# DLRM tower on one core: a sixth one-hot field, another order of loads, and each tile's stages in sequence

## The diff under test

One more field of 1000 rows (25) is picked, and the picked fields start at position 13 instead of 14, so that 20 fields a tile are gathered. The tables of the picked fields are loaded on SyncE's queue behind w1 and w2 instead of on ScalarE's queue behind the ids. The dense inputs are loaded once V's matmuls are out of PSUM, into w2's room, and split after the products of tile 0. VectorE makes all masks before it turns tile 0. Three gathers of tile 1 instead of six stand ahead of the V gathers. TensorE and ScalarE do T, z and the top layers of one tile before T of the next.

```diff
-PICKED = (4, 6, 13, 14, 24)
-PICK0 = 14
+PICKED = (4, 6, 13, 14, 24, 25)
+PICK0 = HALF
-BEFORE_V = 6
-V_AFTER = ((), (0, 1), (2, 3), (4, 5), (6, 7, 8))
+BEFORE_V = 3
+V_AFTER = ((0, 1), (2, 3), (4, 5), (6, 7), (8,), ())
...
-        spare = scratch[:, 4 * HALF * H:2 * VN * H]
+        w2 = sb("w2", [P, F * H])
+        spare = w2[:, B:F * H]
...  SyncE
                 sp.dma_start(w2[:, cols], io["w2"][:, cols]).then_inc(w2_loaded[g], 16)
+            for i in range(n_pick):
+                sp.dma_start(table[:, i * SLICES:(i + 1) * SLICES, :],
+                             tables[PICK0 + i].rearrange("(p s) k -> p s k", s=SLICES)).then_inc(table_loaded, 16)
             sp.dma_start(idx1[:], io["idx1"]).then_inc(idx_loaded[1], 16)
             sp.dma_start(small_all[:], io["small"]).then_inc(small_loaded, 16)
-            for x, name in zip(dense, ("dense", "top1d")):
-                sp.dma_start(x, io[name]).then_inc(dense_loaded, 16)
...
             sp.dma_start(top_all, io["top"]).then_inc(top_loaded, 16)
+            sp.wait_ge(pre_free, PRE)
+            for x, name in zip(dense, ("dense", "top1d")):
+                sp.dma_start(x, io[name]).then_inc(dense_loaded, 16)
...  GpSimd
-            pool.wait_ge(dense_ready, 1)
...  VectorE (split_dense holds the lines that stood ahead of the masks)
-            make_hot(0)
-            make_hot(1)
-            turn(0, 0)
-            products(0, 0, 0)
-            make_hot(2)
-            products(0, 0, 1)
-            make_hot(3)
-            turn(0, 1)
-            make_hot(4)
-            turn(0, 2)
+            for i in range(n_pick):
+                make_hot(i)
+            for g in range(len(TURNS)):
+                turn(0, g)
             for h in range(2):
-                for g in range(1, 4):
+                for g in range(4):
                     products(0, g, h)
+            split_dense()
...  ScalarE
             act.dma_start(pids[:], io["pids"]).then_inc(pids_loaded, 16)
-            for i in range(n_pick):
-                act.dma_start(table[:, i * SLICES:(i + 1) * SLICES, :],
-                              tables[PICK0 + i].rearrange("(p s) k -> p s k", s=SLICES)).then_inc(table_loaded, 16)
...
             for n in range(TILES - 1):
-                take_t(n + 1, n - 1 if n else None)
+                take_t(n, n - 1 if n else None)
+                for h in range(2):
+                    fill_mov(n + 1, h, True)
                 take_z(n)
                 take_h1(n)
+                fill_mov(n + 1, 0, False)
                 take_h2(n)
+                fill_mov(n + 1, 1, False)
...  TensorE
-            make_t(0)
-            pe.wait_ge(dense_ready, 1)
-            pe.wait_ge(top_loaded, 16)
-            for n in range(TILES - 1):
-                make_t(n + 1, n - 1 if n else None)
+            for n in range(TILES):
+                make_t(n, n - 1 if n else None)
                 make_z(n)
                 mlp(n)
-            make_z(TILES - 1, TILES - 2)
-            mlp(TILES - 1)
             top3(TILES - 1)
```

More of the change, by code:

```diff
@@ L189, in build @@
         w1f = sb("w1f", [P, F * F])
-        w2 = sb("w2", [P, F * H])
         vidx = sb("vidx", [P, 4], I32)
@@ L419, in _ @@
             nc.vector.tensor_scalar(cin_bk[:], small["cin_b"], float(K), None, ALU.mult).then_inc(zw_ready, 1)
[L421 to L432, removed]
             def make_hot(i):
@@ L465, in products @@
                 dve.wait_ge(turned[(0, 0, 1, 2)[g]], n + 1)
-                if g > 0 and n == 0:
+                if g == 1 and n == 0:
                     dve.wait_ge(pick_ready, n_pick)
@@ L506, in products, with split_dense @@
                     rectangle(b_pairs + 57, 3, 19, 4, 23, 3).then_inc(prod_ready[h], 1)
-            make_hot(0)
-            make_hot(1)
-            turn(0, 0)
-            products(0, 0, 0)
-            make_hot(2)
-            products(0, 0, 1)
-            make_hot(3)
-            turn(0, 1)
-            make_hot(4)
-            turn(0, 2)
+            def split_dense():
+                dve.wait_ge(dense_loaded, 32)
+                for n, (x, hi, lo) in enumerate(zip(dense, high, part)):
+                    minus = small["minus"][:, 2 * n:2 * n + 2]
+                    for k in range(2):
+                        nc.vector.tensor_copy(hi, x).then_inc(split_step, 1)
+                        dve.wait_ge(split_step, 3 * n + 2 * k + 1)
+                        last = nc.vector.scalar_tensor_tensor(lo[:] if k else x, hi, minus[:, k:k + 1], x,
+                                                              ALU.mult, ALU.add)
+                        if k == 0:
+                            last.then_inc(split_step, 1)
+                            dve.wait_ge(split_step, 3 * n + 2)
+                last.then_inc(dense_ready, 1)
+            for i in range(n_pick):
+                make_hot(i)
+            for g in range(len(TURNS)):
+                turn(0, g)
             for h in range(2):
-                for g in range(1, 4):
+                for g in range(4):
                     products(0, g, h)
+            split_dense()
             dve.wait_ge(pre_free, PRE)
@@ L621, in take_h1 @@
             def take_h1(n):
+                if n == 0:
+                    act.wait_ge(top_loaded, 16)
                 for s in range(4):
@@ L664, in _ @@
                     take_v(v)
[L665 to L668, removed]
             for bk in range(4):
                 act.sem_inc(tps_free[bk], 1)
+            act.wait_ge(preset, 1)
             act.wait_ge(zw_ready, 3)
@@ L674, in _ @@
             for h in range(2):
+                fill_mov(0, h, True)
                 fill_mov(0, h, False)
[L676 to L682, removed]
-            for n in range(TILES - 1):
-                take_t(n + 1, n - 1 if n else None)
[L685 to L688, removed]
+            for n in range(TILES - 1):
+                take_t(n, n - 1 if n else None)
+                for h in range(2):
+                    fill_mov(n + 1, h, True)
                 take_z(n)
                 take_h1(n)
-                if more:
-                    fill_mov(n + 2, 0, False)
+                fill_mov(n + 1, 0, False)
                 take_h2(n)
-                if more:
-                    fill_mov(n + 2, 1, False)
-            take_y(TILES - 2)
+                fill_mov(n + 1, 1, False)
+            take_t(TILES - 1, TILES - 2)
             take_z(TILES - 1)
@@ L779, in make_t, with make_z @@
                             top3(before)
-            def make_z(n, before=None):
+            def make_z(n):
                 par = n % 2
@@ L789, in make_z @@
                         if c == 1 and n2 == Z1_AT:
-                            if before is not None:
-                                top3(before)
                             make_z1(n)
@@ L813, in mlp @@
             def mlp(n):
-                ahead = min(n + 2, TILES)
+                if n == 0:
+                    pe.wait_ge(dense_ready, 1)
+                    pe.wait_ge(top_loaded, 16)
                 for s in range(4):
-                    pe.wait_ge(tps_free[s], 4 * ahead + 1)
+                    pe.wait_ge(tps_free[s], 4 * n + 5)
                     nc.tensor.matmul(tps[s][:, 0:P], part[1][:, s * P:(s + 1) * P], part[0][:, n * P:(n + 1) * P],
```

## The program it belongs to

```python
e = stack([tbl_f[ids[:, f]] for f in range(26)], axis=1)        # (1024, 26, 32)
x1 = einsum("bik,bjk,hij->bhk", e, e, W1) + b1                   # W1 (128, 26, 26)
x2 = einsum("bik,bjk,hij->bhk", x1, e, W2) + b2                  # W2 (128, 128, 26)
z = concat([x1, x2], axis=1).sum(-1)                             # (1024, 256)
h = relu(concat([z, dense_ctx], axis=1) @ W_top1 + b_top1)       # (272, 512)
h = relu(h @ W_top2 + b_top2)                                    # (512, 256)
y = h @ W_top3                                                   # (256, 1)
```

## Baseline

| what | us |
|---|---|
| time, median of 3 runs (lowest, highest) | 310.53 (309.61, 314.65) |
| time of the profiled execution; its span | 308.5; 306.7 |
| TensorE busy / VectorE / ScalarE / GpSimd | 264.3 / 153.9 / 162.1 / 197.6 |
| the gathers of tiles 1 to 7 behind the V gathers (141): first start, landing of the last begins | 59.57, 259.84 |
| first T matmul of tiles 0, 1, 2 and 7 | 66.42, 91.34, 119.63, 264.20 |
| first z matmul of tile 7 | 290.87 |

### One profiled run, no edit

One profiled execution on the slowest core, in us unless ns is written; L12 is line 12 of the kernel. 1 busy time (PEld: TensorE's weight loads), 2 busy tenths in 40 slices (PEclk: granted clock), 3 DMA queues, 4 the chain that ended last, 5 costly groups with the idle time before them and its releaser, 6 DMA issues.

```text
span 306.7 us, 6373 instructions
## 1 busy us (share of the span) xinstructions
PE 264.3 (86%) x2450; PEld 238.7 (78%) x2450; DVE 153.9 (50%) x595; ACT 162.1 (53%) x496; POOL 197.6 (64%) x176
## 2 busy tenths in 40 slices
PE   0609997969509999999999799959999999799997
PEld 0204473649509999999999799959999999699986
DVE  6129989889995078045606640754076207700000
ACT  3014633586465657674765675454657656763303
POOL 5778852888877787777877787788778778000000
PEclk9987999999957999999999999986999999999999
DMA  7939773891110020011002000100010011001000
GB/s 187 333 115 285 181 201 101 293 402 66 18 23 15 13 38 12 15 27 25 11 15 35 15 8 16 35 13 11 15 35 12 14 23 28 4 0 14 11 2 1
DMA packets 20425, 20.45 MB, mean 67 GB/s; under 512 B 3889, under 2 KB 18848, under 8 KB 19627
## 3 DMA queue, kind: packets, MB, share of 16 engines
q1 hardware_dynamic: 13627, 10.71, 12.8%
q0 software_dynamic: 5952, 7.35, 8.9%
q10 hardware_dynamic: 816, 1.99, 2.1%
HBM read 14.81 MB, written 5.22 MB: 65 GB/s over the span
## 4 chain that ended last, share of the span: by engine, by line
POOL 53%; PE 17%; issue 15%; DMA 7%; SPq 4%; ACT 2%; ACTq 1%; POOLq 0%; DVE 0%
POOL rows L347 51%; DMA pids_dram<-pids 5%; PE tps L774 5%; PE zps L795 5%; PE tps L722 4%; SPq L320 4%; POOL scratch L365 2%; DMA udram<-scratch 1%; PE tps L825 1%; PE mps L834 1%; DMA rows<-in_tbl,idx 1%; ACTq L559 1%; PE zps L843 1%; ACT mov L582 0%; ACT L562 0%
## 5 line engine op out<-in xcount | busy, mean ns | idle before, releaser
L347 POOL DMA_INDIRECT rows<-in_tbl,idx x168 | 191.0, 1137 | 53.6 <-issue 50.9
L774 PE MATMUL tps<-mov,prod 128*127 128x112 f32 (+1 forms) x1024 | 121.7, 282 | 20.2 <-ACT mov L582 19.8
L774 PEld LDWEIGHTS tps<-mov,prod 128*127 128x127 f32 (+1 forms) x1024 | 119.3, 198 | 23.4 <-issue 15.1
L602 ACT COPY T<-tps 127x272 f32<-127x272 f32 (+1 forms) x128 | 46.4, 366 | 41.6 <-PE tps L774 35.8
L455 DVE STREAM_TRANSPOSE emb<-rows 128x448 f32<-128x448 f32 (+2 forms) x24 | 14.5, 605 | 94.4 <-DMA rows<-in_tbl,idx 94.3
L582 ACT COPY mov<-emb 32x208 f32<-32x208 f32 x128 | 47.8, 373 | 21.9 <-DVE emb L455 20.4
L795 PE MATMUL zps<-T,V 127*128 127x128 f32 (+1 forms) x464 | 54.5, 275 | 0.0
L795 PEld LDWEIGHTS zps<-T,V 127*128 127x128 f32 (+1 forms) x464 | 53.1, 192 | 0.0
L483 DVE TENSOR_TENSOR prod<-emb 128x32 f32<-128x32 f32 (+4 forms) x320 | 42.6, 201 | 0.0
L475 DVE TENSOR_TENSOR prod<-emb 128x640 f32<-128x640 f32 (+4 forms) x80 | 38.7, 519 | 0.0
L722 PE MATMUL tps<-w,w1f 128*128 128x512 f32 (+3 forms) x48 | 21.4, 610 | 17.7 <-DMA w<-in_w 10.6
(11 more groups left out here) (52 smaller groups left out, 144.2 us busy)
## 6 DMA issues: line engine op xcount, KB each, us to landing
udram<-scratch SPq DMA_DIRECT2D x22, 169.0 KB
rows<-in_tbl,idx POOLq DMA_INDIRECT x168, 2.4
w<-in_w SPq DMA_DIRECT2D x2, 832.0 KB, 10.0
late<-pids_dram ACTq DMA_DIRECT2D x1, 1280.0 KB, 6.1
late<-in_top SPq DMA_DIRECT2D x1, 1028.0 KB, 11.7
small<-in_small SPq DMA_DIRECT2D x1, 793.5 KB, 13.4
cross<-T SPq DMA_DIRECT2D x8, 84.5 KB
T<-in_tbl ACTq DMA_DIRECT2D x5, 125.0 KB
```

The costliest lines, as they stand in the source:

```text
L347: nc.gpsimd.indirect_dma_start(out=rows[par][:, f * K:(f + 1) * K], out_offset=None, in_=tables[f], in_offset=bass.IndirectOffsetOnAxis(ap ...
L602: last = nc.scalar.copy(dst[:, :, :, u0:u0 + EVAC], src)
L774: last = nc.tensor.matmul(tps[bk][0:RN[c], v * w:(v + 1) * w], prod[h][:, u, R0[c]:R0[c] + RN[c]], mov[h][:, u, :, :], start=True, stop=True)
```

## Expected

TensorE was to set the pace from T of tile 1 at 97 us; 97 + 6 x 27.3 = 261, plus 14.6 and 16 us, gave a span near 292; with 2 to 4 us for timed runs, 294 us, range 287 to 303.

## Timing with the edit

The kernel now needs 4.5% less time.

The kernel after takes 296.1 us (median of 4 runs, 295.05 to 296.74) against 312.59 us (309.61 to 317.14) of the kernel before, measured beside it; the ratio is 0.9546, 95% interval 0.9484 to 0.9608. This ratio compares fast executions alone and leaves out two slow ones of the kernel before (314.65 and 317.14 us), so it is nearer 1 than the quotient of the medians. The profiled execution took 295.52 us, its span is 293.7 us.

A forecast was written before the change was run, and what follows sets the result against it.

The forecast's parts named there:

- TensorE sets the pace: From T of tile 1 on, TensorE should pace the kernel at 26.94 us a tile, with the gathers ending ahead of it.
- the opening: Start of the kernel: with table loads off ScalarE's queue, udram writes and V gathers start about 9 us sooner.
- T of tile 1: On TensorE, after the wait between T and z of tile 0: forecast to start near 97 us.
- six tiles: TensorE from T of tile 1 to T of tile 7: 6 x 27.3 us, from 97 to 261.
- the work from T of tile 7 to the end: The tail after 261 us: 14.6 us of T and 16 us from z to the end.
- paced by GpSimd: Middle of the kernel before: 21 row gathers a tile, each later tile's T waiting for the last of them.
- The relay through DRAM: z right behind its own T: about 5 us after cross starts against 6.3 us of z matmuls, about 0.3 us a tile.
- The first layer: In the opening: forecast to end 7 to 8 us sooner, near 31.5 us instead of 39.
- The V gathers: GpSimd's gathers for V, in the opening: forecast to start about 9 us sooner.
- The sixth field: In the opening: adds eight masks and 96 small matmuls, about 3 us.
- The gathers were forecast to end near 245 us: GpSimd: the 137 gathers left, at 1.42 us each, end near 245 us, ahead of TensorE.
- The strongest way to the other side: Relay and evacuations 3 us late every tile, id store still slow: 24 and 7 us, time about 325 us.

## Afterwards

### Why the prediction was right

It put the time at 294 us, in a range of 287 to 303 us, and the span near 292 us; measured were 296.1 us and 293.7 us. The sum came out with the right mechanism in its second half (TensorE sets the pace and one tile stands behind the last T) and a wrong one in the first (the opening), and its errors partly cancelled: T of tile 1 came 4.5 us later than forecast, six tiles took 1.3 us less than the sum gave them, and the work from T of tile 7 to the end 1.0 us less.

- **The main cause is the order of T, z and the top layers.** With everything else of the change and the old order the kernel took 307.94 us, 0.998 of before (0.994 to 1.003). The new order alone gave 0.974 (0.958 to 0.991) and, on a second chip, 0.970; the other parts add to the gain only on top of it. In the old order TensorE cannot touch z of tile 0 until T of tile 1 is done, so it idles for tile 1's rows (10.56 us before; 20.60 us with the other parts of the change in place), and z and top layers of two tiles stand behind the last T. In sequence, the 12.0 us of z and top layers of tile 0 go into that wait. T of tile 7 starts at nearly the same time in the two profiles (264.20 us before, 264.08 after), for different reasons; behind it stand 42.5 and 29.6 us.
- **The kernel before was said to be paced by GpSimd, each later tile's T waiting for the last gather.** That was too strong: of tiles 2 to 7 three waited, 6.8 us in all. The larger cost of the old order was the wait ahead of T of tile 1 and the second tile of z and top layers at the end.
- **That TensorE sets the pace from tile 1 on** was right for the profile after, by a narrow margin: 26.94 us a tile, T of tile 7 at 264.08 where 261 was forecast. In a second profile of the same kernel three T stages waited for gathered rows, 3.0 us in all. The sum had counted the order's gain without naming it: it put one tile behind the last T, and spoke of the order only as a cost, the exposed relay.
- **The relay through DRAM** was forecast at 0.3 us a tile, as 5 us from its start. In the profile it was in time in seven of the eight tiles, and cost 0.9 us once (27.85 us from T of tile 6 to T of tile 7 instead of 26.94; there 6.1 us passed from its start to the matmul that uses it, and TensorE waited 0.64 us).
- **The opening did not come out as forecast.** The first layer did end where it should, at 32.1 us against a forecast 31.5, and the ids' store did fall from 15.29 us to under 5. But then ScalarE waited 8.7 us for the udram writes, which SyncE could issue only from 16.34 us on, behind the six table loads that had moved to its queue and a load (`small`) whose issue had grown from 0.75 to 5.24 us. The V gathers started 2.6 us sooner instead of 9. VectorE started V at 77.38 us instead of 71, with 3.06 us of it spent waiting for the dense inputs, and T of tile 1 began at 101.53 us instead of 97. The sixth field, put at about 3 us of the opening, moved T of tile 1 by 4.3 us (97.21 us without it, everything else of the change in place). With the old opening, the order and the sixth field, T of tile 1 began at 99.03 us, the span was 291.0 us and the time 292.77 us: the moved loads and the late split were no part of the gain. By two traces of the whole change they made its span 2.7 and 3.4 us longer; the two kernels were not timed beside each other.
- **The gathers were forecast to end near 245 us, well ahead of TensorE.** The last started at 255.71 us and its rows were transposed at 258.64, 5.4 us before T of tile 7. Two errors add up: the row gathers behind V's started at 55.22 us, 4.7 us later than forecast, and each took 1.46 us instead of 1.42, 6 us over all 137. A gather that is left alone takes 0.94 us and the next comes 0.30 us later; the longer ones all lie beside VectorE instructions with two inputs, though many of the others do too. Six gathers that overlap V took 2.02 to 3.02 us. Before, the dense split and about half of tile 0's products ran ahead of these gathers; after, the split and all of the products run beside them, so there are fewer gathers but not less stretching (mean 1,168 ns of 137 against 1,124 ns of 141); that this overlap is the reason is argued, not shown. The Trainium skill says, in "SBUF — State Buffer", section "Who interferes with whom", that a VectorE instruction with two SBUF inputs contends with a GpSimd instruction that reads SBUF, and it calls the ports that the two share an exclusive lock. The trace agrees in that the gathers under V, after the first, come every 2.33 to 2.73 us, and V's instructions there last 2.29 to 2.70 us.
- **The sixth field pays because gathers pace the order alone.** With five fields, the old loads and the new order, TensorE waited 10.2 us for gathered rows in five of tiles 2 to 7, and T of tile 7 started at 266.40 us though T of tile 1 had started at 93.11. With the sixth field added to that, T of tiles 2 to 7 waited for no gather and T of tile 7 started at 261.39, and on one chip the time went from 301.0 us (300.2 to 306.8) to 292.8 us (291.5 to 293.3). With the old order the field gave nothing.
- **The strongest way to the other side**, a relay 3 us late in every tile and a slow store of the ids, did not occur: the relay cost 0.9 us in all.

What stays open: how much of the loss by the new opening belongs to SyncE's busy queue, how much to the split on VectorE ahead of V, and how much to the other changes there (all masks first, three gathers of tile 1 instead of six ahead of V); no run parts them.

### What to carry to other kernels

Where one engine works through several stages of each tile and the first stage waits for data, put the later stages of the tile that is ready into that wait: running the first stage one tile ahead helps only where its data is there in time, and it leaves a whole extra tile of later stages behind the last arrival. Count the tail from the last arrival, since a saving there is real even if the arrivals do not move. A load moved off one queue can hold up the queue that it moves to; and before moving a stage to a later place on an engine, see which work of another engine it will then overlap.

### What the runs showed of the hardware

SyncE's issue of the six table loads took 6.35 us and that of `small` 5.24 us, where before the five table loads took 2.17 us in all on ScalarE's queue and `small` 0.75 us on SyncE's. An engine that only issues DMAs can thus be the one that is late.

A gather of 128 rows took 0.94 us where VectorE left it alone and 2.02 to 3.02 us beside V's two-input instructions.

The kernels whose T stages of tiles 2 to 7 waited longest for gathered rows varied most from run to run: the kernel before (6.8 us of waits in its profile) took 306.2 to 318.9 us on one chip, the order alone (10.2 us) 296.8 to 303.6 on another. With short waits or none the spread was smaller: everything but the order (2.1 us) took 306.8 to 309.4 us, the whole change (3.0 us) 293.6 to 296.3, the order and the sixth field with the old opening (none) 291.5 to 293.3. Why is not shown; behind a wait of 3.12 us the granted clock was 0.53 (nearly throughout the lower level, 1.2 instead of 2.4 GHz), and 32 matmuls took 6.85 us instead of 3.79.
